# Routed expert layers: tiles of 128 instead of 256 rows, and four weight buffers instead of two

### What is the reference?

```python
def _L0_ffn_ref(x, gate_w, gate_b, w1, b1, w2, b2, gamma, beta):
    gate_logits = x @ gate_w + gate_b
    topk_vals, topk_idx = jax.lax.top_k(gate_logits, K)          # K = 2 of 16
    topk_w = jax.nn.softmax(topk_vals, axis=-1)
    h = jax.nn.relu(jnp.einsum('bsh,ehf->bsef', x, w1) + b1)     # h 256, f 512
    expert_out = jnp.einsum('bsef,efh->bseh', h, w2) + b2
    ...
    moe = jnp.sum(topk_w[..., None] * sel, axis=2)
    ...
def _L2_ffn_ref(x, Wr, br, ln_g, ln_b, W1, b1, W2, b2):
    ...
    xe = xn[None, :, :] * ln_g[:, None, :] + ln_b[:, None, :]
    h = jax.nn.gelu(jnp.einsum('end,edh->enh', xe, W1) + b1[:, None, :], approximate=False)   # 2 of 8, d 256, h 1024
    y = jnp.einsum('enh,ehd->end', h, W2) + b2[:, None, :]
    ...
    out = (weights[:, :, None] * sel).sum(axis=1)
```

### What does the change do?

The routed layers of the blocks 0 and 2 are built with `parts=1`, so a tile is 128 rows of one expert. By the worst-case formula, (2 x 3125 + experts x (tile - 1)) // tile, block 0 has 64 tiles in place of 40 and block 2 has 56 in place of 32. All weight buffers of the routed layers (block 1 too) have four sets in place of two, and the load for a tile is issued three tiles ahead in place of one. Each tile still loads its expert's weights, and issues the same number of spare scatters as before.

```diff
+AHEAD = 4
...
-        w1s = sb("w1s", [128, 2, KC, F])
-        w2s = sb("w2s", [128, 2, NF, D])
-        b1s = sb("b1s", [128, 2, NF])
-        b2s = sb("b2s", [128, 2, D])
-        lns = sb("lns", [128, 2, 2 * KC])
+        w1s = sb("w1s", [128, AHEAD, KC, F])
+        w2s = sb("w2s", [128, AHEAD, NF, D])
+        b1s = sb("b1s", [128, AHEAD, NF])
+        b2s = sb("b2s", [128, AHEAD, D])
+        lns = sb("lns", [128, AHEAD, 2 * KC])
...
-            w_in = [sem("w_in0"), sem("w_in1")]
+            w_in = [sem(f"w_in{k}") for k in range(AHEAD)]
...
-                return (s // each) % 2
+                return (s // each) % AHEAD
...
-                return 16 * LOADS * (s // each // 2 + 1)
+                return 16 * LOADS * (s // each // AHEAD + 1)
...
-                    k = e % 2
-                    if e >= 2:
-                        sp.wait_ge(tile_done, (e - 1) * each)
+                    k = e % AHEAD
+                    if e >= AHEAD:
+                        sp.wait_ge(tile_done, (e - AHEAD + 1) * each)
...
-                load(0)
+                for e in range(AHEAD - 1):
+                    load(e)
                 for s in range(NS):
-                    if s % each == 0 and s // each + 1 < NE:
-                        load(s // each + 1)
+                    if s % each == 0 and s // each + AHEAD - 1 < NE:
+                        load(s // each + AHEAD - 1)
...
-        route = Routing(nc, ctx, "f0", E0, 2)
+        route = Routing(nc, ctx, "f0", E0, 2, parts=1)
...
-        route = Routing(nc, ctx, "f2", E2, 2)
+        route = Routing(nc, ctx, "f2", E2, 2, parts=1)
```

### Where does the old version spend its time?

The page is one execution under the profiler, slowest core; times in us unless marked ns, Lnnn a source line. Parts: engine busy times, 40 slices in busy tenths (PEclk is TensorE's granted clock), DMA queues, the critical chain, the costliest instruction groups (busy, mean ns, idle before and its releaser), DMA issues. The chain is left out here.

```text
span 6988.9 us, 68193 instructions
## 1 busy us (share of the span) xinstructions
PE 4230.0 (61%) x17738; PEld 2966.1 (42%) x17738; DVE 3512.6 (50%) x8546; ACT 1876.0 (27%) x4929; POOL 2993.7 (43%) x3029
## 2 busy tenths in 40 slices
PE   0022667777777497376665591555445994577659
PEld 0000334444444375134444581334324883344536
DVE  8700578888888511536554205553244112555347
ACT  0000056666666121013343120000011221144321
POOL 0777033333332155116666453666502443466520
PEclk9985688888888698688877695777776997799779
DMA  1001033333333165243336232333602663333220
GB/s 40 3 20 27 8 91 98 98 98 98 98 98 84 59 211 158 69 151 90 91 90 84 72 96 68 91 93 92 83 13 93 188 188 95 87 88 88 75 43 19
DMA packets 364928, 600.62 MB, mean 86 GB/s; under 512 B 122830, under 2 KB 248895, under 8 KB 361175
## 3 DMA queue, kind: packets, MB, share of 16 engines
q0 software_dynamic: 162496, 359.47, 21.5%
q1 hardware_dynamic: 202060, 236.87, 10.9%
HBM read 517.26 MB, written 78.63 MB: 85 GB/s over the span
## 5 line engine op out<-in xcount | busy, mean ns | idle before, releaser
L1674 POOL DMA_INDIRECT g0e_got<-g_table,g0e_rc x496 | 474.0, 956 | 1072.4 <-DVEq L1834 730.4
L1427 POOL DMA_INDIRECT g1e_got<-g_table,g1e_rc x496 | 489.5, 987 | 502.3 <-DMA g1e_rc<-rec_dst 269.7
L1427 POOL DMA_INDIRECT g2e_got<-g_table,g2e_rc x496 | 477.7, 963 | 326.6 <-issue 141.0
L1427 POOL DMA_INDIRECT g3e_got<-g_table,g3e_rc x440 | 428.3, 973 | 367.9 <-issue 116.7
L1483 PE MATMUL g2e_pa<-g2e_got,g2e_placew 128*125 128x256 f32 x992 | 339.6, 504 | 364.9 <-DVEq L1585 232.2
L1762 PE MATMUL g0e_spread<-g0e_expanded,g0e_by_tile 128*125 128x512 bf16 x992 | 415.6, 509 | 179.8 <-ACT g0e_spaced L1711 144.6
L2639 PE MATMUL f_p<-f_w2s,f_hid 128*128 128x256 f32 (+1 forms) x2176 | 500.9, 387 | 37.0 <-ACT f_hid L2659 24.9
L257 POOL DMA_INDIRECT rec_dst<-bydst_rc,bydst_sloti x391 | 402.7, 1030 | 271.5 <-DVEq L450 150.3
L2628 PE MATMUL f_p<-f_xt,f_w1s 128*128 128x256 f32 (+1 forms) x2176 | 499.5, 387 | 30.5 <-DMA f_b2s<-in_L_ffn_b 11.6
L1711 ACT ACTIVATE g0e_spaced<-g0e_spread 125x512 bf16<-125x512 f32 x992 | 499.4, 627 | 20.7 <-remote 7.5
L2659 ACT ACTIVATE f_hid<-f_p,f_b1s 128x256 f32<-128x256 f32 (+1 forms) x544 | 248.8, 471 | 855.9 <-PE f_p L2628 519.0
(11 more groups left out here) (656 smaller groups left out, 8230.9 us busy)
## 6 DMA issues: line engine op xcount, KB each, us to landing
f_w1s<-in_L_ffn_W SPq DMA_DIRECT2D x32, 1024.0 KB
f_w2s<-in_L_ffn_W SPq DMA_DIRECT2D x32, 1024.0 KB
g_table<-g1t_out SPq DMA_DIRECT2D x25, 896.0 KB
f_w1s<-in_L_ffn_w SPq DMA_DIRECT2D x40, 512.0 KB
f_w2s<-in_L_ffn_w SPq DMA_DIRECT2D x40, 512.0 KB
f_results<-f_y SPq DMA_DIRECT2D x88, 224.0 KB
f_b2s<-in_L_ffn_b SPq DMA_DIRECT2D x80, 128.0 KB
f_w1s<-in_L_ffn_w SPq DMA_DIRECT2D x9, 1024.0 KB
```

What stands on the lines that cost most here:

```text
L1427: pool.indirect_dma_start(got[:, g % GOTS, j, :], None, table, bass.IndirectOffsetOnAxis(rc[:, g * GT + j, idx:idx + 1], 0))\
L1674: pool.indirect_dma_start(got[:, s, j, :], None, table, bass.IndirectOffsetOnAxis(rc[:, sl, j, R_IDX:R_IDX + 1], 0)).then_inc(got_in[s], 16)
```

### How fast was the old version?

| | |
|---|---|
| median of 3 runs | 6986.5 us (6982.4 to 6991.9) |
| the profiled execution's own time, its span | 6990.7 us, 6988.9 us |
| PE busy, share of the span | 4230.0 us, 61% |
| DVE, ACT, POOL busy | 3512.6, 1876.0, 2993.7 us |
| DMA moved | 600.62 MB, mean 86 GB/s |
| first products with w1 (L2628), all routed layers | 2176 matmul records, 499.5 us busy |
| second products with w2 (L2639) | 2176 matmul records, 500.9 us busy |
| first and last weight load, block 0 | 2398 us, 2741 us |
| first and last weight load, block 2 | 5341 us, 5806 us |

### What did the forecast say?

Block 0 was to be bound by GpSimd and DMA, block 2 by TensorE and DMA level; +18 and +18 us, less some 6 us, gave +30 us: 7016 us, range 6974 to 7065 us.

### Faster or slower?

Slower: a run takes 0.58% more time than it did.

| | before | after |
|---|---|---|
| median of 8 runs each | 6989.4 us (6982.4 to 6994.4) | 7027.8 us (7024.9 to 7034.9) |
| ratio | | 1.0058 (95% interval 1.0047 to 1.0069), slower |
| span of the profiled execution | 6988.9 us | 7030.6 us |
| expert stage of block 0 (128-row tiles after) | 361.4 us | 416.4 us |
| expert stage of block 1 (four buffers alone) | 289.5 us | 289.3 us |

A stage is counted from VectorE's last step of the dispatch to the first gather of the results. So the spans' 41.7 us are +55.0 in block 0 and -12.5 in block 2, and no other part moves by more than 2.3 us.

What follows compares the result with a forecast made beforehand.

Steps and rivals of the forecast that it cites:

- slower, by about 0.5%: Whole kernel: forecast 7016 us, +30 us; slower 0.62, within 0.2% 0.21, faster by over 0.2% 0.17.
- block 0, +18 us predicted: Block 0 turns from TensorE to GpSimd and DMA, at 5.4 us per tile: 64 x 5.4 = 346 against 328 us.
- block 0's DMA traffic as a second limit: Block 0: DMA work per tile falls from 5.7 to about 4.8 us if never pausing, limiting the stage along with GpSimd.
- block 2, +18 us predicted: Block 2 has TensorE and DMA level, at 8.5 us per tile: 56 x 8.5 = 476 against 458 us.
- The other side: Deep prefetch keeps DMA off the path: block 2 451 us, block 0 320 us, whole about 6966 us; faster 0.17.
- what TensorE saves: Fewer padded slots, 10240 to 8192 and 8192 to 7168; TensorE needs 4.5 us per tile in block 0, 8.1 in block 2.
- the prefetch: Routed layers: earlier weights, together with shorter ends, give back some 6 us.

### Why the kernel became slower, and where the prediction was right or wrong

**The main cause.** The change made block 0's tiles so short that the four indirect transfers that GpSimd issues in each of them hold TensorE up. Each tile of 128 rows needs one gather and carries three scatters for a later layer. GpSimd issues one of these each 1.27 us, so it needs 5.1 us per tile, where TensorE needs 4.24. But tiles take neither 4.24 nor 5.1 but about 6.3 us, since TensorE's signals reach the other engines late: in a stall at 2597 us ScalarE was idle for 7.25 us and started 3.4 us after the recorded end of the products it waited for, and TensorE then ran at half clock. Why the signals are late is open. Block 0 went from 361.4 to 416.4 us, block 2 from 497.4 to 484.9 us, and the kernel from 6989.4 to 7027.8 us.

Four runs close in on this, the last three executed once each. With no scatters in block 0 its stage took 287.2 us, 129 less: TensorE's idle time in front of the second products fell from 102.2 to 14.9 us, and its busy time for the same work from 301.5 us at a granted clock of 0.86 to 259.1 us at 0.97. With two scatters per tile in place of three it took 307.8 us, and the whole kernel took 6952.5 us against 6992.0 us for the kernel before on the same chip: this one number turns the loss into a gain. With almost all weight loads left out but the scatters kept, it still took 414.7 us. With 8-byte gathers in place of the scatters, 418.4 us.

**Right by luck: slower, by about 0.5%.** The prediction was 7016 us, 30 more than before, in a range of 6974 to 7065, with slower at 0.62; measured were 7027.8, 38.4 more. The sum got there by two errors of opposite sign: it had +18 and +18 us for the two blocks, and they were +55.0 and -12.5.

**Wrong in size: block 0, +18 us predicted, +55.0 measured.** The step said that GpSimd's four transfers take 5.0 us of each tile and estimated 5.4 us per tile. It named the right engine and read its issue interval rightly from one row, but took that interval for nearly the whole cost. (Its time before was also a little low: 24 loads in 200 us are 8.3 us per tile, not 8.2, and make the estimate +13 us.) Where four transfers go with each short tile, one comes through each 1.56 to 1.58 us (190 in 300 us in the changed kernel, 128 in 200 us without the loads, 191 in 300 us with gathers), so four make 6.3 us. The Trainium skill, "Perfetto Trace Analysis", section "DMA Instruction — SWDGE (GPSIMD)", says that the recorded end of such an instruction is the end of descriptor writing and not of the transfer. The trace agrees: the gathers of the results are recorded with 1.2 us each, and they landed 3.8 to 4.4 us after their issue.

**Wrong: block 0's DMA traffic as a second limit.** The prediction took 4.8 us per tile for it. Without scatters the same weights, gathers and stores went through at 4.26 us per tile and 344 GB/s. The DMA engines were not the limit of block 0 in the changed kernel: removing nearly all weight loads changed the stage by 2 us.

**Wrong in sign: block 2, +18 us predicted, -12.5 measured.** The prediction estimated 8.5 us per tile, because TensorE's 8.05 us and DMA's 8.0 us were so near each other. Measured were 7.75 us: TensorE needed 0.3 us less than estimated, and the DMA engines ran at a share of 1.0 and 325 GB/s beside it without holding it up:

```profile
5657.07 3.72 PE L2641 MATMUL f_p<-f_w2s,f_hid 128*128 128x256 f32 x16 [0.24 <-ACT f_hid L2661]
...
5660.63 3.73 PE L2630 MATMUL f_p<-f_xt,f_w1s 128*128 128x128 f32 x32
```

Scaling a share of busy time by bytes gave 8.0 us "if they never pause"; in truth the same engines moved those 2.5 MB in 7.75. Only the tiles at the start of block 2 that carry five scatters and a gather each (6 x 1.27 = 7.6 us of GpSimd) were slow, about 9.8 us. With 263 scatters in place of 71 block 2 took 580.9 us.

**The other side, as the prediction put it**, was block 2 at TensorE's pace with DMA off the path, and block 0 at 5.0 us per tile, 6966 us in all. Block 2 did just that once its scatters were sent. Block 0 came near it only with two scatters per tile (4.55 us), and then the kernel took 6952.5 us.

**Right: what TensorE saves.** Sixteen first products of 128 columns were priced from a tail of the last layer (3.73 us with 125 columns), and they take 3.73 us. The predicted 4.5 us of TensorE per tile of block 0 is 4.24.

**Right, and more than it said: the prefetch.** It was given some 6 us. With tiles of 256 rows the four buffers alone made the kernel 0.27% faster (block 0 by 23 us), and with tiles of 128 rows going back to two made it 4.35% slower than before, since each load of block 2 was then issued only 2.8 us after the one before had landed, at 11.4 us per tile. The change is a good prefetch and smaller tiles that need it, spoiled in block 0 by a side job sized for the long tiles.

**Open.** Why TensorE's signals are late when GpSimd issues several indirect transfers in a row wasn't settled. That GpSimd's 5.1 us are more than TensorE's 4.24 is not the whole rule: in block 2 six transfers, 7.6 us, are less than the 7.75 us of a tile, and with 263 scatters there such tiles took about 10.2 us, while GpSimd waited 2.8 us per tile and the first products' signals came in bursts. In block 0 tiles with one, three and four transfers took 4.26, 4.55 and about 6.3 us. Between 2450 and 2690 us the transposes' signal reached VectorE over 1.5 us late in 13 of 38 tiles of the changed kernel, in 13 of 38 without the loads and in 20 of 38 with gathers, but in none of them with two scatters per tile, with no scatters, or in the kernel before. In 12 of the 13 stalls of the changed kernel VectorE goes on 1.6 to 1.8 us after the recorded end of GpSimd's last transfer, as if the signals had to wait for it; that is a coincidence in time, not a mechanism shown. The fall of the clock to one half comes after the idleness. An estimate of its part is the 42 us by which TensorE's busy time in block 0 differs with and without scatters, a third of the 129 us.

### What carries over to other kernels?

When a tile is made shorter, everything that is done once per tile gets more frequent: list each engine's work per tile, the side jobs too, and compare it with the new tile time, not the old one. A sum that stays just below it is no proof of room (7.6 us of transfers in tiles of 7.75 us made them 9.8 to 10.2 us), so the side job should be tried with less per tile. Work handed to an engine "because it's idle" (three scatters per tile) has to be scaled with the tile; here two in place of three made the difference between 0.6% slower and, in one run, 0.6% faster. And a busy share of 0.6 on GpSimd was no sign of room: its transfers limited the stage all the same.

### What did the runs show of the hardware?

- Indirect transfers of 128 rows came through at one per 1.56 to 1.58 us when a tile of block 0 had four of them, while the profile records 0.96 us and a smallest interval of 1.27 us; with three per tile TensorE waited for little (4.55 us per tile, 4.26 without scatters). The stage's time was the same within 4 us for 8-byte writes and 8-byte reads, and with 43 or 224 GB/s moved in all.
- TensorE's signals arrived up to several microseconds after the recorded end of the product (3.4 us at 2597 us) where GpSimd issued several indirect transfers in a row, and none came late in the stretches with one transfer per tile; four of them that belong to products 0.45 us apart came within 0.18 us.
- After a stall of 4.4 us the granted clock was 0.50 and eight second-product records took 3.43 us instead of 1.99.
- Weight loads in pieces of 1 to 4 KB ran at a DMA share of 1.0 and 324 to 344 GB/s for 200 us and more, with TensorE 94 to 97% busy beside them.
